# Reciprocal sums spread by turning products, their wide copy moved ahead, and the first weights loaded and split in another order

## The diff under test

Three things change. (1) The reciprocal sums are turned by `pe.transpose` in place of `pe.matmul` with the identity, and on ACT the widening copy of a step stands ahead of that step's exponentials. (2) The q and k weights are loaded in two parts each, columns 0 to 127 first, with x of batch 0 in four pieces between them; the first split handles only those 128 columns. (3) The other splits are shared out: ACT makes the high parts of the rest of q and of v, POOL the low part of v and both parts of Wo (in steps 6 to 9 of batch 0), DVE the rest of q and k at the start and the cross-attention weights in step 1. The v projection follows the product of the v bias with Wo, and the addition of that product to the output bias moves to step 3. The rows of x of batch 0 are loaded after the last stacks of that batch, and get their bias in step 14.

```diff
@@
         wv_staged = flat[:, 0:KT * H].rearrange("p (k n) -> p k n", k=KT)
-        wx_staged = flat[:, KT * H:KT * H + 2 * CT * DX].rearrange("p (w c d) -> p w c d", w=2, c=CT)
+        wx_staged = flat_t[:, 2 * KT * S:2 * KT * S + 2 * CT * DX].rearrange("p (w c d) -> p w c d", w=2, c=CT)
 
@@
         def _(sp):
-            sp.dma_start(wq_staged, io["w_qkv"][0]).then_inc(s_win[0], 16)
-            sp.dma_start(x_staged, io["xt"][0]).then_inc(s_xraw, 16)
+            def load_first(w):
+                dst = (wq_staged, v)[w]
+                sp.dma_start(dst[:, :, 0:P], io["w_qkv"][w][:, :, 0:P]).then_inc(s_win[w], 16)
+
+            load_first(0)
+            for k in range(KT):
+                sp.dma_start(x_staged[:, k, :], io["xt"][0, :, k, :]).then_inc(s_xfirst[k], 16)
+                if k == 1:
+                    load_first(1)
             for dst, src in [(qk_bias[:], io["qk_bias"]), (x_bias[:], io["x_bias"]), (v_bias[:], io["v_bias"]),
@@
                 sp.dma_start(dst, src).then_inc(s_cst, 16)
-            sp.dma_start(v[:], io["w_qkv"][1]).then_inc(s_win[1], 16)
-            sp.dma_start(wv_staged, io["w_qkv"][2]).then_inc(s_win[2], 16)
-            sp.dma_start(wx_staged, io["w_x"]).then_inc(s_win[3], 16)
-            sp.dma_start(x[:], io["Wo"].rearrange("(k p) n -> p k n", p=P)).then_inc(s_win[4], 16)
+            for w in range(2):
+                sp.dma_start((wq_staged, v)[w][:, :, P:H], io["w_qkv"][w][:, :, P:H]).then_inc(s_win[2 + w], 16)
+            sp.dma_start(wv_staged, io["w_qkv"][2]).then_inc(s_win[4], 16)
+            sp.dma_start(x[:], io["Wo"].rearrange("(k p) n -> p k n", p=P)).then_inc(s_win[6], 16)
 
@@
                     load_parts(0, g, w)
-            sp.wait_ge(s_wq, 7)
+            sp.dma_start(wx_staged, io["w_x"]).then_inc(s_win[5], 16)
 
-            def entry(i, last):
-                apart(sp, s_x2out, 16 * TT * i + 16, s_passed["sp"])
+            def load_rows(i):
+                if i == 0:
+                    apart(sp, s_wq, 7, s_passed["sp"])
+                    apart(sp, s_wosplit, KT, s_passed["sp"])
+                else:
+                    apart(sp, s_x2out, 16 * TT * i + 16, s_passed["sp"])
                 sp.dma_start(x[:], io["x"][bass.ds(i * S, S), :].rearrange("(t p) n -> p t n", p=P)
                              ).then_inc(s_xin, 16)
+
+            def entry(i, last):
+                if i:
+                    load_rows(i)
                 for g in range(2, NG):
@@
                         load_parts(i, g, w)
+                    if i == 0 and g == NG - 1:
+                        load_rows(0)
 
@@
                         low_qk(i, g, w)
-                    if st == G + 2:
+                    if i == 0 and 6 <= st < 6 + KT:
+                        k = st - 6
+                        pool.wait_ge(s_win[6], 16)
+                        pool.tensor_copy(w_o[0][:, k, :], x[:, k, :]).then_inc(s_wox, 1)
+                        pool.wait_ge(s_wox, k + 1)
+                        pool.tensor_tensor(w_o[1][:, k, :], x[:, k, :], w_o[0][:, k, :].bitcast(F32),
+                                           ALU.subtract).then_inc(s_wosplit, 1)
+                    if st == (NH - 2 if i == 0 else G + 2):
+                        if i == 0:
+                            pool.wait_ge(s_wq, 7)
                         pool.wait_ge(s_xin, 16 * i + 16)
@@
 
-            for g in range(2):
-                for w in range(2):
-                    low_qk(0, g, w)
-            pool.wait_ge(s_wq, 7)
+            for w in range(2):
+                low_qk(0, 0, w)
+            for k in range(KT):
+                pool.wait_ge(s_whi, 1 + k + 1)
+                pool.tensor_tensor(w_qkv[1][:, 2, k, :], wv_staged[:, k, :], w_qkv[0][:, 2, k, :].bitcast(F32),
+                                   ALU.subtract).then_inc(s_wv, 1)
+                if k % 2:
+                    low_qk(0, 1, k // 2)
             for i in range(B - 1):
@@
 
-                act.wait_ge(s_xraw, 16 * e + 16)
+                if e:
+                    act.wait_ge(s_xraw, 16 * e)
                 for k in range(KT):
+                    if e == 0:
+                        act.wait_ge(s_xfirst[k], 16)
                     act.activation(xt[0][:, k, :], x_staged[:, k, :], ACT.Copy).then_inc(s_xhi, 1)
@@
                         act.wait_ge(s_xlo, KT * i + KT)
+                        if i == 0:
+                            act.wait_ge(s_wv, KT)
+                            act.wait_ge(s_wq, 6)
                     elif hd % G == 0 and n == 1:
@@
                         copy_turned(st - LAG, 2)
-                    if st < NH:
-                        exponentials(st)
-                    if turns and st in USE_AT:
-                        copy_turned(st - LAG, 1)
-                        copy_turned(st - LAG, 2)
                     if st in SUMS_AT:
@@
                                        ACT.Copy).then_inc(s_inv, 1)
+                    if st < NH:
+                        exponentials(st)
+                    if turns and st in USE_AT:
+                        copy_turned(st - LAG, 1)
+                        copy_turned(st - LAG, 2)
                     if st in COPY_QK_AT:
@@
             split_x(0)
-            act.wait_ge(s_wq, 2)
+            act.wait_ge(s_win[2], 16)
+            act.activation(w_qkv[0][:, 0, :, P:H], wq_staged[:, :, P:H], ACT.Copy).then_inc(s_whi, 1)
+            act.wait_ge(s_wq, 3)
             slots = Slots(None)
-            for g in range(2):
-                for w in range(2):
-                    copy_qk(0, g, w, slots, ("next", "qk"[w], g))
+            for w in range(2):
+                copy_qk(0, 0, w, slots, ("next", "qk"[w], 0))
+            act.wait_ge(s_win[4], 16)
+            for k in range(KT):
+                act.activation(w_qkv[0][:, 2, k, :], wv_staged[:, k, :], ACT.Copy).then_inc(s_whi, 1)
+            for w in range(2):
+                copy_qk(0, 1, w, slots, ("next", "qk"[w], 1))
             copy_v(slots, range(TT))
@@
                 for w, g in tiles:
-                    if slots.i is None and g == 0:
-                        pe.wait_ge(s_wq, (1, 3)[w])
+                    if slots.i is None:
+                        pe.wait_ge(s_wq, (1, 2, 4, 5)[2 * g + w])
                     for k in range(KT):
@@
                             pe.wait_ge(s_v, TT * i + TT)
+                            if i == 0:
+                                pe.wait_ge(s_wq, 7)
                         for c in range(TT):
@@
                             pe.wait_ge(s_clo, CT * i + CT)
+                            if i == 0:
+                                pe.wait_ge(s_wq, 6)
                         product(slots.bank(("x", w))[:], [(w_x[a][:, w, c, :], ct[b][:, c, :])
@@
                         for t in range(TT):
-                            mm = pe.matmul(slots.bank(("inv", g))[:, t * P:(t + 1) * P],
-                                           inv_sb[:, t * P:(t + 1) * P], ident[:],
-                                           start=True, stop=True)
+                            mm = pe.transpose(slots.bank(("inv", g))[:, t * P:(t + 1) * P],
+                                              inv_sb[:, t * P:(t + 1) * P], ident[:])
                         mm.then_inc(s_a, 1)
@@
                         if t == 0:
+                            if i == 0 and k == 0:
+                                pe.wait_ge(s_wosplit, KT)
                             pe.wait_ge(s_atl, NG * i + k + 1)
@@
             project_next_qk(0, slots, NEXT_QK)
-            pe.wait_ge(s_wq, 4)
-            project_v(slots, range(TT))
-            pe.wait_ge(s_prep, 3)
-
             pe.wait_ge(s_vb, 1)
-            pe.wait_ge(s_win[4], 16)
+            pe.wait_ge(s_win[6], 16)
             for k in range(KT):
@@
             mm.then_inc(s_vwo, 1)
-            pe.wait_ge(s_wq, 7)
+            pe.wait_ge(s_wv, KT)
+            project_v(slots, range(TT))
+            pe.wait_ge(s_prep, 3)
             for i in range(B - 1):
@@
 
-            def split_x(e):
+            def low_rest(w):
+                dve.tensor_tensor(w_qkv[1][:, w, :, P:H], (wq_staged, v)[w][:, :, P:H],
+                                  w_qkv[0][:, w, :, P:H].bitcast(F32), ALU.subtract).then_inc(s_wq, 1)
 
-                for k in range(KT):
+            def split_x(e, first=0, end=KT):
+
+                for k in range(first, end):
                     dve.wait_ge(s_xhi, KT * e + k + 1)
@@
                                           ALU.mult).then_inc(s_ntop, 1)
+                    if i == 0 and st == 1:
+                        dve.wait_ge(s_win[5], 16)
+                        dve.tensor_copy(w_x[0][:], wx_staged).then_inc(s_wxhi, 1)
+                        dve.wait_ge(s_wxhi, 1)
+                        dve.tensor_tensor(w_x[1][:], wx_staged, w_x[0][:].bitcast(F32), ALU.subtract).then_inc(s_wq, 1)
+                        dve.wait_ge(s_wv, KT)
+                    if i == 0 and st == 3:
```

(29 more changed lines are left out.)

## The computation

```python
qkv = x @ Wqkv + bqkv                       # 16 heads of 32
scores = q @ k.T / sqrt(32) + alibi_causal  # -(i-j)*slope, -inf for j>i
attn = softmax(scores) @ v
x = layernorm(x + attn @ Wo + bo)
query, key = ctx @ Wq.T + bq, ctx @ Wk.T + bk    # ctx: 512 x 256, query: 512 x 128
x = layernorm(x + softmax(query @ key.T) @ x)
# two rounds of: 6 of 8 gated experts and 2 shared ones, h = silu(h @ Wsw + b) * h
x = layernorm(x + feed_forward(x))
```

## The kernel as it stood

| what | value |
|---|---|
| median of three runs | 1464.47 us (1459.6 to 1466.17) |
| the profiled execution's own time | 1465.27 us |
| its span | 1463.6 us |
| PE busy over the span | 1383.7 us, 95% |
| DVE, ACT, POOL busy over the span | 59%, 37%, 12% |
| first 11 us: PE, DVE busy | 0.70, 5.17 us |
| 11 to 31 us: PE, DVE busy | 18.52, 15.23 us |
| 41 to 140 us (heads of batch 0 and its tail): PE, DVE, ACT, POOL busy | 89.34, 68.25, 67.34, 25.65 us |
| 140 to 260 us: PE, DVE, ACT, POOL busy | 109.63, 81.56, 72.64, 27.64 us |
| 495 to 1463 us (feed-forward): PE busy | 941.34 us of 968 |
| one 128x2048 split on DVE: high, low part | 1.23 to 1.44, 2.29 us (3.26 from `a_probs`) |
| one 128x512 subtraction on DVE, on POOL | 0.69, 1.44 us |

### One profiled run, no edit

How to read it: one execution, slowest core, us unless ns; L and a number is a source line. 1 busy time by engine, 2 the same in 40 slices (tenths; PEclk the granted TensorE clock), 3 DMA queues, 4 the chain that set the end, 5 groups by cost and what they waited for, 6 DMA issues and landing times.

```text
span 1463.6 us, 18738 instructions
## 1 busy us (share of the span) xinstructions
PE 1383.7 (95%) x6856; PEld 1128.1 (77%) x6856; DVE 868.2 (59%) x1938; ACT 538.1 (37%) x1185; POOL 182.4 (12%) x200
## 2 busy tenths in 40 slices
PE   6889989998998869999999999999999999999997
PEld 5667867766876658888888888888888888888886
DVE  5666586566667658765546554456554545644655
ACT  2783485286268325423122213212222212212321
POOL 2222132132122115510000000000000000000000
PEclk9999999999999979999999999999999999999999
DMA  7713740860382034300011100110200101210100
GB/s 262 184 44 102 228 118 30 242 175 16 117 243 72 1 117 127 118 29 30 15 58 34 68 0 1 43 57 1 72 31 1 37 8 58 65 37 1 34 11 29
DMA packets 50987, 106.75 MB, mean 73 GB/s; under 512 B 6048, under 2 KB 11936, under 8 KB 49232
## 3 DMA queue, kind: packets, MB, share of 16 engines
q1 hardware_dynamic: 50896, 105.56, 23.9%
HBM read 73.99 MB, written 31.56 MB: 72 GB/s over the span
## 4 chain that ended last, share of the span: by engine, by line
PE 61%; DVE 1%; ACT 0%; DMA 0%; issue 0%; SPq 0%; POOLq 0%; POOL 0%; DVEq 0%
PE ring L1272 24%; PE acc L1343 23%; PE ring L1332 12%; PE ring L1296 1%; PE ring L1319 1%; PE acc L1389 0%; PE acc L1362 0%; DMA stage<-in_Wsu 0%; PE ring L1414 0%; DVE stats L1543 0%; DVE stage L1539 0%; DVE h_lo L1484 0%; DVE g_lo L1503 0%; DVE h L1497 0%; SPq L1128 0%
## 5 line engine op out<-in xcount | busy, mean ns | idle before, releaser
L1245 ACT ACTIVATE ring<-ring,b_sw 128x512 f32<-128x512 f32 x128 | 84.7, 662 | 375.6 <-PE ring L1332 375.6
L1497 DVE TENSOR_TENSOR h<-h,ring 128x512 f32<-128x512 f32 x128 | 87.6, 684 | 207.3 <-ACT ring L1245 207.2
L1272 PE MATMUL ring<-x_parts_hi,w_up_hi 128*128 128x512 f32 x512 | 201.5, 394 | 1.6 <-DVE w_up_lo L1455 1.1
L1272 PE MATMUL ring<-x_parts_hi,w_up_lo 128*128 128x512 f32 x512 | 200.1, 391 | 0.0
L1272 PE MATMUL ring<-x_parts_lo,w_up_hi 128*128 128x512 f32 x512 | 200.0, 391 | 0.0
L1231 ACT ACTIVATE h<-ring,b_up 128x512 f32<-128x512 f32 x128 | 88.3, 690 | 216.1 <-PE ring L1272 198.8
L475 ACT ACTIVATE a_probs<-a_probs,a_ntop 128x512 f32<-128x512 f32 (+3 forms) x256 | 140.8, 554 | 29.6 <-DVE a_ntop L812 26.0
L808 DVE CUSTOM_DVE_ANT_0 a_probs<-a_s,a_dist 128x512 f32<-128x512 f32 (+3 forms) x256 | 110.2, 487 | 60.5 <-PE a_s L662 59.5
L1483 DVE CAST h_hi<-h 128x512 fp32r<-128x512 f32 x128 | 54.5, 425 | 126.4 <-ACT h L1231 126.4
L1272 PEld LDWEIGHTS ring<-x_parts_hi,w_up_hi 128*128 128x128 f32 x512 | 96.5, 188 | 22.4 <-DVE w_up_lo L1455 1.8
L1272 PEld LDWEIGHTS ring<-x_parts_hi,w_up_lo 128*128 128x128 f32 x512 | 96.5, 189 | 20.4
(11 more groups left out here) (213 smaller groups left out, 2710.9 us busy)
## 6 DMA issues: line engine op xcount, KB each, us to landing
qk_parts<-a_nat SPq DMA_DIRECT2D x32, 512.0 KB, 3.0
a_stack_q<-qk_parts SPq DMA_DIRECT2D x48, 256.0 KB, 5.2
a_stack_k<-qk_parts SPq DMA_DIRECT2D x48, 256.0 KB, 6.6
wb<-expert_weights SPq DMA_DIRECT2D x48, 256.0 KB, 3.5
a_probs_t<-in_xt SPq DMA_DIRECT2D x4, 1024.0 KB, 4.9
a_x<-in_x SPq DMA_DIRECT2D x4, 1024.0 KB, 8.4
x_rows<-a_x SPq DMA_DIRECT2D x16, 256.0 KB, 6.3
stage<-x_rows SPq DMA_DIRECT2D x16, 256.0 KB, 4.9
```

The costliest lines, as they stand in the source:

```text
L1245: act.activation(z[:], z[:], ACT.Silu, bias=b_sw[:, sw_of(u), m:m + 1]).then_inc(s_silu, 1)
L1272: mm = pe.matmul(bank(c, (f"h{m}", u))[:], w_up[a][:, u, k, m * P:(m + 1) * P], xt[b][:, k, :], start=(k == 0 and n == 0), stop=(k == KT - ...
L1497: dve.tensor_tensor(h[:, m, :], h[:, m, :], bank(c, (f"z{m}", u))[:], ALU.mult).then_inc(s_zread, 1)
```

## On the chip

New time over old: 0.9912, so faster.

The changed kernel takes 1451.35 us (median of 5 runs, 1447.27 to 1455.82) against 1464.23 us for the kernel before (5 runs). The ratio is 0.9912, with a 95% interval of 0.9892 to 0.9932: 12.9 us faster. The profiled execution had a span of 1446.8 us and took 1448.56 us; it is one of the shorter ones, so the profile flatters the median by 3 us.

The account below looks back on a forecast made before the run. The prediction took PE, busy 95% of the span, as the bound. It summed 7 us (spread), 6 us (waits) and 5 us (start) to 18 us, less 1 for new waits: 1447.5 us, range 1438 to 1459.

Parts of the forecast that it names:

- its three terms: Spread as transposes 7 us, shorter PE waits for widened sums 6 us, earlier start 5 us: 18 us, less 1.
- The spread: Spreading of reciprocal sums in the heads: 7 us from transposes and 6 us from the earlier widening copy.
- 7 us of PE work: Each spread of four tiles takes four PE records instead of eight, about 0.45 us less, 16 times.
- 6 us of waiting: PE's 11.0 us of waits for widened sums mostly go with the copy ahead of exponentials; counted 5 to 7 us.
- The start: Loads and splits before the first scores: PE begins near 6 us, first scores near 36, gaining 5 us.
- first scores near 36: In batch 0, the first scores come near 36 us instead of 40.91: 5 us.
- near 6: At the start, PE begins near 6 us instead of 10.30, with a shorter first split and an earlier first load.
- wait there again for 1 to 3 us: Later in the start, the chain of loads, rest of weights, k low part may make PE wait 1 to 3 us.
- the wait of 1.19 us: PE's wait of 1.19 us before the first scores falls away because the bias addition moves.
- The risk named: POOL's splits and reordered ACT list delay PE in every batch, ending at 1470 us; slower by over 0.5%: chance 0.03.

## Review

### Why the prediction was right, and where it was not

The forecast was 1447.5 us, 17 us less than before; the kernel took 1451.35 us, 12.9 us less, inside the range of 1438 to 1459 us. The sum was near, but two of its three terms were wrong in opposite ways, and that they nearly cancelled is luck.

**The main cause.** The gain comes from the spreading of the reciprocal sums alone. With the transposes and the earlier widening copy, and the loads and splits of the start left as they were, the kernel took 1448.79 us against 1463.49 us, 14.7 us less. With the new start alone it took 1466.09 us, 2.6 us more. The two add up to the measured change within 1 us. About half of those 14.7 us is a shorter path for PE, and the rest a higher granted clock.

**The spread was forecast to bring 13 us; it brought 14.7.** The two terms, 7 us of PE work and 6 us of waiting, had their mechanisms right by the profile: a spread takes 0.60 us of PE instead of 1.06, and the waits of PE for the widened sums fell from 11.0 us in 12 places to 4.1 us in 4. Each half alone brought about 7.5 us. But they did not turn into time one for one. In a batch without a drop of the clock, the distance from its first spread to the next batch's first is 121.50 us before (186.55 to 308.05 us) and 119.63 us after (183.64 to 303.27 us): 1.9 us a batch, 7.5 us over four. The transposes save 1.8 us of PE work a batch. Alone they shorten such a batch by 1.3 us (to 120.23 us); with the copy already ahead they shorten it by only 0.4 us (119.58 us with four transposes a spread, 119.97 us with eight). There PE is busy for 11.4 of the 13.6 us between two spreads, so part of the saved work becomes idle time: from the first spread to the second it takes 13.62 us with the shorter spread and 13.63 us with the longer one.

**The other half is the granted clock, which the prediction left out.** In the profile before, PE falls from 2.4 to 1.2 GHz six times in the heads, each time in a stretch of short scores, transposes and the spread; in the profile after, never. One batch shows the price: with two drops in it, of about 7 us at half clock each, the distance that is 121.50 us without a drop was 126.77 us in the same profile. Over the runs, the mean granted clock was 0.9821 before and 0.9883 with the two spread changes, on one chip, and 38 runs of the kernel before give 9.9 us for each 0.01: 6.1 us of a mean gain of 13.5 us. The test was to put the saved work back in another form: with each transpose issued twice, 0.44 us a spread, the gain over before on the same chip shrank from 14.7 to 6.8 us, the clock was only 0.0021 above that of before and not 0.0062, and a batch without a drop became 0.4 us longer, 1.6 us over four. So what the transposes save when added to the earlier copy is mostly clock. That the pause ahead of the spread alone sets off the drops is not so: with the copy ahead and products, the pause was gone in all but the last spread of each batch, and the profile had seven drops, three of them at spreads without a pause. Which part of the stretch sets them off stays open. How often they come differs from run to run (the full change was measured at clocks of 0.981 to 0.990, and 1455.8 to 1447.3 us), so the six and none of two profiles are examples; the mean clocks carry the argument.

The Trainium skill, page "TensorE: Matmul & The Clock Gate", part 4, PE-mode transpose, says that the full clock does not engage for transposes, because they do not count as PE being busy in the same way. By that alone, replacing products by transposes should have cost clock. Here it did the opposite: with the copy ahead, on one chip, the mean clock went from 0.9831 with products to 0.9883 with transposes, and each of them took the same 0.27 us as a record of the products, at a granted clock of 1.00. The measurement decides: here a spread of 0.60 us kept more clock than one of 1.04 us, and the kind of instruction made no difference that the runs show.

**The start was forecast to bring 5 us and cost 2.6.** The failed step is "first scores near 36". PE did begin sooner, though at 7.21 us and not near 6: the first weights were split by 5.1 us, but PE then waited for the low part of the first piece of x. Its products also started 0.43 us apart until 13.9 us, where before they did until 14.3 us, against 0.23 us behind that, so part of the 3.1 us went into slower products. The third of the four projection tiles still ended 2.2 us ahead (19.9 against 22.1 us), and the fourth 3.8 us behind (28.6 against 24.8 us), because its inputs do not arrive in time. The prediction had PE wait there again for 1 to 3 us; the place was right and the price too small: PE waits 4.09 us for the low part of the rest of k, and when it starts again the clock is at half for its first products (0.55 in the window from 24 to 26 us). First scores came at 42.78 us instead of 40.91, although the wait of 1.19 us ahead of them fell away as forecast. With the product of the v bias and Wo moved into that pause, the wait was 0.95 us, the first scores came at 39.54 us, and the span of the profile was 3.5 us shorter; the kernel took 1449.5 us, and its five runs overlap with those of the full change. So the trace shows that the pause and the half clock behind it delay the first scores. That they are the whole loss of 2.6 us is not shown: one profile with the old start had its first scores at 42.69 us too, after a half-clock stretch from 16 to 21 us, and by the clocks of the runs the loss goes with a lower mean clock (0.9792 against 0.9821), of which the start is only a part.

Part of the pause comes from the sharing. On DVE the high part of 128x1536 took 2.04 us, where 128x2048 had taken 1.23 to 1.44 before, and the low part 2.70 us, where the same shape took 1.76 us 6 us earlier with POOL idle; a 128x512 cast just ahead of them took 1.55 us beside POOL and 0.42 us without it. The subtractions of POOL that ran beside them took 4.73 us for two, and 2.51 us for two when DVE was idle. The Trainium skill, page "GPSIMD Engine Reference", section 1, Specifications, says that POOL shares its interfaces to the on-chip memory with DVE and contends with DVE instructions that have two inputs there or run in a mode that uses two ports; the trace agrees. By these durations (the cast at three quarters of the 1.23 us of 128x2048 without POOL) the sharing made DVE some 3 us later, an estimate. No run took POOL's part away, so its share in the 4.09 us is not tested.

**The risk named, that POOL or the reordered ACT list would delay PE in every batch,** did not come: ACT's wait for POOL stayed at 4.8 us in 4 places, and the one batch that could be compared without a drop became 1.9 us shorter.

### What to carry to other kernels

Where PE is only just busy, look at the granted clock in short windows around its light stretches before pricing a change: here some 6 us of a gain of 13.5 us was clock, and issuing four cheap transposes twice lost half of the whole gain again. Compare runs on the same chip, or at the same clock: here the runs of the kernel before differed by 2.2 us in their mean between two chips. Work moved to a second and third engine to start PE sooner pays only if the next tile's inputs also come in time; compare the end of the last product before the first real consumer, not the start of the first, and put work that is ready into the pause. DVE and POOL splitting at once cost both: subtractions took 1.5 times as long on DVE and 1.9 times on POOL.

### What was not expected of the hardware

- Issuing 0.44 us more of transposes at 16 places, 7 us of PE time, took some 6 to 8 us, although a batch without a drop became only 0.4 us longer. The mean granted clock of a run was 0.0021 above before instead of 0.0062.
- The two halves of the spread change brought 7.6 and 7.7 us alone and 14.7 together, as if they were independent. By the clock they are not: apart they raise its mean by 0.0018 and 0.0010, together by 0.0062; the rest of the gain is 4.7 and 4.7 us apart and 7.4 together.
- In the kernel before, a run's mean granted clock alone accounts for nearly all of its spread of 9 us (correlation -0.98 over 38 runs).
